# Small VectorE steps in other instruction forms, in a graph layer with a routed feed-forward network

**Profile.** How to read it: one execution, slowest core, us unless ns; L and a number is a source line. 1 busy time by engine, 2 the same in 40 slices (tenths; PEclk the granted TensorE clock), 3 DMA queues, 4 the chain that set the end, 5 groups by cost and what they waited for, 6 DMA issues and landing times.

```text
span 728.0 us, 10695 instructions
## 1 busy us (share of the span) xinstructions
PE 523.9 (72%) x3032; PEld 417.7 (57%) x3033; DVE 516.8 (71%) x1035; ACT 435.1 (60%) x837; POOL 466.8 (64%) x402
## 2 busy tenths in 40 slices
PE   0355357685888498857896699758984898489695
PEld 0044245473776368734874487537772687368575
DVE  3757567877686858895987688877877687957600
ACT  5562352267957587648764886469575966275162
POOL 6584355776579747984788668875787578856000
PEclk9977566796999789987998699969996899899989
DMA  8999999479964976599759975896669464237222
GB/s 274 283 246 262 256 364 292 152 167 317 260 188 100 255 239 187 141 229 222 208 161 209 221 213 154 172 280 180 181 157 204 104 193 114 62 93 199 59 80 72
DMA packets 156344, 141.00 MB, mean 194 GB/s; under 512 B 81611, under 2 KB 121716, under 8 KB 156276
## 3 DMA queue, kind: packets, MB, share of 16 engines
q1 hardware_dynamic: 136612, 107.92, 56.5%
q0 software_dynamic: 9984, 23.09, 12.9%
q10 hardware_dynamic: 9680, 9.21, 4.4%
HBM read 105.42 MB, written 17.86 MB: 169 GB/s over the span
## 4 chain that ended last, share of the span: by engine, by line
PE 33%; DVE 22%; ACT 15%; issue 11%; DMA 8%; DVEq 5%; POOL 2%; SPq 2%; ACTq 0%; POOLq 0%
PE slot_ps L920 11%; PE ffn_ps L1007 7%; DVE acc L1154 4%; PE ffn_ps L991 4%; DMA at<-mask 3%; ACT h L724 3%; PE ffn_ps L1017 3%; ACT mask L841 3%; ACT rank L753 2%; DVE score L1275 2%; ACT away L782 2%; ACT onehot L793 2%; DVE left_at L1185 2%; DVEq L1122 2%; PE ffn_ps L957 2%
## 5 line engine op out<-in xcount | busy, mean ns | idle before, releaser
L920 PE MATMUL slot_ps<-onehot,xsplit 128*128 128x512 f32 (+1 forms) x704 | 213.7, 430 | 60.2 <-DVE acc L1154 58.4
L1154 DVE TENSOR_TENSOR acc<-slot_ps,acc 128x896 f32<-128x896 f32 (+5 forms) x184 | 177.4, 969 | 108.8 <-PE slot_ps L920 108.0
L619 POOL DMA_INDIRECT gath<-feature_table,idx x200 | 206.0, 1030 | 67.5 <-issue 48.6
L920 PEld LDWEIGHTS slot_ps<-onehot,xsplit 128*128 128x128 f32 x704 | 135.6, 214 | 91.1 <-POOL onehot L635 38.8
L635 POOL TENSOR_SCALAR onehot<-rank,ranks 128x896 fp32r<-128x896 bf16 (+1 forms) x64 | 145.2, 2269 | 28.0 <-PE slot_ps L920 26.2
L1007 PE MATMUL ffn_ps<-hT,wst 128*128 128x128 f32 x1024 | 135.5, 285 | 5.7 <-ACT hT L741 4.1
L1007 PEld LDWEIGHTS ffn_ps<-hT,wst 128*128 128x128 f32 x1024 | 130.6, 199 | 12.4 <-issue 9.0
L741 ACT ACTIVATE hT<-ffn_ps,wst 128x128 f32<-128x128 f32 x256 | 80.7, 373 | 44.9 <-PE ffn_ps L1007 43.6
L753 ACT ACTIVATE rank<-prep_ps 128x448 bf16<-128x448 f32 x128 | 62.7, 548 | 34.4 <-PE prep_ps L1033 34.2
L841 ACT ACTIVATE mask<-adj_sb 128x1024 bf16<-128x1024 uint32 x56 | 58.0, 1049 | 26.5 <-DMA at<-mask 15.4
L793 ACT ACTIVATE onehot<-rank,ranks 128x896 fp32r<-128x896 bf16 x64 | 65.7, 1037 | 3.4 <-PE slot_ps L920 3.3
(11 more groups left out here) (162 smaller groups left out, 799.0 us busy)
## 6 DMA issues: line engine op xcount, KB each, us to landing
wst<-folded_weights SPq DMA_DIRECT2D x128, 257.0 KB, 3.2
adj_sb<-in_adj_dram SPq DMA_DIRECT2D x64, 512.0 KB, 6.6
folded_weights<-wst ACTq DMA_DIRECT2D x34, 256.0 KB, 6.5
hT<-in_L_ffn_Wr_dram SPq DMA_DIRECT2D x26, 256.0 KB, 8.2
xs<-in_x_dram SPq DMA_DIRECT2D x8, 512.0 KB, 4.2
feature_table<-xn SPq DMA_DIRECT2D x8, 512.0 KB, 5.0
x<-in_x_dram SPq DMA_DIRECT2D x8, 512.0 KB
out_dram<-h SPq DMA_DIRECT2D x16, 256.0 KB, 2.5
```

Of the source, the lines that this page charges most:

```text
L619: pool.indirect_dma_start(gath[:, j, :], None, tables[b], bass.IndirectOffsetOnAxis(ap=idx[:, b % 2, 0, j:j + 1], axis=0)).then_inc(signal ...
L920: mm = pe.matmul(slot_ps[n % 2][:, c0:c1], rows, onehot[:, unit(n), c0:c1], start=(part == 0), stop=(part == PARTS - 1))
L1154: dve.tensor_tensor(acc[:, f % 2, 0:cols], slot_ps[n % 2][:, 0:cols], acc[:, f % 2, 0:cols], ALU.max).then_inc(s_max, 1)
```

**Old kernel.**

- median of 3 runs: 725.66 us (723.13 to 726.55)
- the profiled execution: 729.86 us
- its span in the trace: 728.0 us
- busy: TensorE matmul, VectorE, GpSimd, ScalarE: 523.9, 516.8, 466.8, 435.1 us
- share of the span: 72%, 71%, 64%, 60%
- chain that ended last: TensorE, VectorE, ScalarE, issue, DMA: 33%, 22%, 15%, 11%, 8%
- mean granted TensorE clock: 0.867 of full speed

**Reference program.**

```python
# x: 8 x 1024 x 128 float32; adj: 8 x 1024 x 1024 int32, sparse
# _L0_gnn_ref, S = 25
scores = jnp.where(A != 0, -arange(N), -inf)        # the neighbours with the lowest indices first
vals, idx = jax.lax.top_k(scores, S)
agg = max over the valid ones of X[idx]             # and of 0 where degree <= S
out = relu(concatenate([X, agg]) @ W + b)
# _L0_ffn_ref: 64 tiles of 128 tokens, 16 experts, one shared expert, 2 layers
h = relu(x @ Wi.T + bi)
for l in range(2):
    h = relu(h @ Ws[l].T + bs[l] + h @ Wr[l, route].T + br[l, route] + h)
return h @ Wo.T + bo

x = x + _L0_gnn_ref(adj, _layernorm(x), gnn_W, gnn_b)
x = x + _L0_ffn_ref(_layernorm(x), route_id, Wi, bi, Wr, br, Ws, bs, Wo, bo)
```

**Patch.** Newton's step for the reciprocal square root takes four instructions instead of five, and its reciprocal is kept in a free stretch of PSUM. The seven list comparisons become one over a broadcast, with `place` in PSUM. The two scalars of other `tensor_scalar` steps become one scalar and one tensor (`scalar_tensor_tensor`): the spreads, and the totals, whose constants are in a new tile `edge`. The two maxima of the hub's last piece become one instruction, and the gathers wait for its result instead of for the first maximum. The tables of positions are written in another way, with the same positions.

```diff
+        edge = sb("edge", [ROWS, 2])
+        inverse = prep_f[1][:, FREE0:FREE0 + 2 * IT].rearrange("p (a t) -> p a t", a=2)
@@ gpsimd, at the start
+            pool.memset(edge[:, 0:1], 0.0).then_inc(s_places, 1)
+            pool.memset(edge[:, 1:2], -float(NONE)).then_inc(s_places, 1)
@@ gather
                 if j == HALF * part and b > 0:
-                    pool.wait_ge(reduced, b)
+                    pool.wait_ge(s_redA if part == 0 else s_hub, b)
@@ vector
-            def newton_rstd(out_r, v, sd, tmp):
-                r, e = tmp[:, 0], tmp[:, 1]
+            def newton_rstd(out_r, v, sd, r, e):
                 step(dve.reciprocal(r, sd))
-                step(dve.tensor_tensor(e, r, r, ALU.mult))
-                step(dve.tensor_tensor(e, e, v, ALU.mult))
-                step(dve.tensor_scalar(e, e, -0.5, 1.5, ALU.mult, ALU.add))
-                step(dve.tensor_tensor(out_r, r, e, ALU.mult))
+                step(dve.tensor_tensor(e, r, v, ALU.mult))
+                step(dve.scalar_tensor_tensor(out=e, in0=r, scalar=-0.5, in1=e, op0=ALU.mult, op1=ALU.mult))
+                step(dve.scalar_tensor_tensor(out=out_r, in0=e, scalar=1.5, in1=r, op0=ALU.add, op1=ALU.mult))
@@ keep_left
-                step(dve.tensor_scalar(left_spread[:, :], left_top[:, :], 0.0, lane[:, 0:1], ALU.is_equal, ALU.mult))
+                step(dve.scalar_tensor_tensor(out=left_spread[:, :], in0=left_top[:, :], scalar=0.0,
+                                              in1=lane[:, 0:1].to_broadcast([P, 8]), op0=ALU.is_equal, op1=ALU.mult))
@@ left, at LIST_AT
-                    step(dve.scalar_tensor_tensor(out=place[:, :], in0=flag[:, :], scalar=-float(UNLISTED),
+                    place = small[:, 3 * TT + 2 + NG:4 * TT + 2 + NG]
+                    step(dve.scalar_tensor_tensor(out=place, in0=flag[:, :], scalar=-float(UNLISTED),
                                                   in1=small[:, 2 * TT:3 * TT], op0=ALU.mult, op1=ALU.add))
-                    for t in range(TT):
-                        ins = dve.tensor_scalar(listed[:, t, :], number[:, :], place[:, t:t + 1], None, ALU.is_equal)
+                    ins = dve.tensor_tensor(listed, number[:, :].unsqueeze(1).to_broadcast([P, TT, P]),
+                                            place.unsqueeze(2).to_broadcast([P, TT, P]), ALU.is_equal)
@@ count
-                step(dve.tensor_scalar(empty[:, :], totals[:, :], NONE - 0.5, -float(NONE), ALU.is_ge, ALU.mult))
+                step(dve.scalar_tensor_tensor(out=empty[:, :], in0=totals[:, :], scalar=NONE - 0.5,
+                                              in1=edge[:, 1:2].to_broadcast([ROWS, P]), op0=ALU.is_ge, op1=ALU.mult))
                 step(dve.tensor_tensor(counts[:, 1, :], empty[:, :], totals[:, :], ALU.add))
-                dve.tensor_scalar(counts[:, 0, :], counts[:, 1, :], caps[:, 0:1], 0.0, ALU.subtract, ALU.max
-                                  ).then_inc(s_counts, 1)
+                dve.scalar_tensor_tensor(out=counts[:, 0, :], in0=counts[:, 1, :], scalar=caps[:, 0:1],
+                                         in1=edge[:, 0:1].to_broadcast([ROWS, P]), op0=ALU.subtract, op1=ALU.max
+                                         ).then_inc(s_counts, 1)
@@ rows_to_gather
-                dve.tensor_scalar(spread[:, :], top[:, h, 0:TOPK], 0.0, lane[:, 0:1], ALU.is_equal, ALU.mult)
+                dve.scalar_tensor_tensor(out=spread[:, :], in0=top[:, h, 0:TOPK], scalar=0.0,
+                                         in1=lane[:, 0:1].to_broadcast([P, TOPK]), op0=ALU.is_equal, op1=ALU.mult)
@@ reduce_half, the last piece
-                    larger(half_max[:, :], gath[:, 13, :], half_max[:, :]).then_inc(s_redB, 1)
                     if b > 0:
                         dve.wait_ge(s_nT, 3 * b)
-                    dve.tensor_scalar(hub[:, h, :], half_max[:, :], floor[:, b % 2, h:h + 1], None,
-                                      ALU.max).then_inc(s_hub, 1)
+                    dve.scalar_tensor_tensor(out=hub[:, h, :], in0=gath[:, 13, :], scalar=floor[:, b % 2, h:h + 1],
+                                             in1=half_max[:, :], op0=ALU.max, op1=ALU.max).then_inc(s_hub, 1)
```

More of the change, by code:

```diff
@@ L67 @@
 DVE_HOT = [q for q in FOLDS if q not in ACT_HOT and q not in POOL_HOT]
+ACT_AHEAD = 5
+POOL_AHEAD = 5
+DVE_AHEAD = 4
 AWAYS = 1
@@ L115, in gnn_ffn_program @@
[L115 to L121, removed]
+    MASK_AT = [[0, 1, 2, 3, 4, 5, 6], [1, 2, 3, 4, 7, 9, 10]]
+    STATS_AT = [29, 35, 37, 41]
+    NORM_AT = [2, 7]
@@ new lines, in gnn_ffn_program @@
+    STD_AT = [2, 7]
+    NEWTON_AT = [3, 8]
+    XN_AT = [[3, 4, 5, 6], [11, 13, 14, 16]]
+    HI_AT = [7, 18]
+    RANK_PE = [[8, 9, 10, 11, 12, 13, 14, 15], [16, 18, 20, 22, 28, 32, 37, 38]]
+    RANK_ACT = [[8, 9, 10, 11, 12, 13, 14, 15], [16, 18, 20, 22, 28, 32, 37, 38]]
+    TOP_AT = [[8, 9, 10, 11, 12, 13, 14, 15], [11, 13, 17, 20, 21, 22, 25, 27]]
+    ROWS_AT = [16, 28]
+    ADJ_NEXT_AT = [9, 12]
+    REDUCE_AT = [[26, 27, 36, 37], [14, 24, 31, 34]]
+    SUM_AT = [4, 6]
+    SUM_STATS_AT = [5, 7]
@@ L122, in gnn_ffn_program @@
+    H0_AT = [9, 11]
+    XT_PE = 0
+    XT_ACT = 0
+    HUBT_PE = 1
+    HUBT_ACT = 1
+    GNN_AT = [2, 3, 4, 5]
+    TURN_PE = [12, 13]
+    TURN_ACT = [12, 13]
+    W_PE = [14, 15, 16, 17]
+    W_ACT = [14, 15, 16, 17]
+    LAYER_PE = [[19, 20, 21, 22, 23, 24, 25, 26], [27, 28, 29, 30, 31, 32, 33, 34]]
+    LAYER_ACT = [[19, 20, 21, 22, 23, 24, 25, 26], [27, 28, 29, 30, 31, 32, 33, 34]]
+    OUT_AT = [36, 39]
+    Y_AT = [37, 40]
     VERDICT_AT = 24
     SPLIT_AT = 20
-    GATHER_AT = {29: [0], 30: [1], 32: [2], 33: [3], 35: [4], 36: [5], 38: [6], 39: [7], 41: [8], 42: [9]}
@@ L383, in gnn_ffn_program, with at @@
         block = ctx.enter_context(nc.Block())
+        def at(table, p):
+            return [i for i, place_ in enumerate(table) if place_ == p]
         def positions():
@@ L494, in _ @@
                         load_x(s + 1)
-                    if p == TOP_AT[s > 0][0] + 1 and s + 1 < B:
+                    if p == ADJ_NEXT_AT[s > 0] and s + 1 < B:
                         sp.wait_ge(s_mask, s * TT + TT)
@@ L527, in _ @@
                 if 0 <= k < B:
-                    if p - 1 in LAYER_AT[0]:
-                        i = LAYER_AT[0][p - 1]
+                    for i in at(LAYER_ACT[0], p - 1):
                         e = sp.value_load(route[0:1, k * IT + i:k * IT + i + 1], min_val=0, max_val=NE)
@@ L533, in _ @@
                                      ).then_inc(s_w[i], 16)
[L534 to L539, removed]
+                    if k + 1 < B:
+                        for i in at(LAYER_ACT[1], p - 1):
+                            sp.wait_ge(s_r[1], k * IT + i + 1)
+                            load_expert(k + 1, i)
+                    for g in at(Y_AT, p):
                         sp.wait_ge(s_y, 2 * k + g + 1)
@@ L611, in gather @@
             def gather(b, j):
-                part, signal, reduced = (0, s_gathA, s_redA) if j < HALF else (1, s_gathB, s_redB)
+                part, signal = (0, s_gathA) if j < HALF else (1, s_gathB)
                 if j == 0:
@@ L672, in _ @@
                     left_rows(s - 1)
-                if 1 <= s <= B and p in LEFT_GATHER_AT:
-                    left_gather(s - 1, LEFT_GATHER_AT[p])
+                if 1 <= s <= B:
+                    for j in at(LEFT_GATHER_AT, p):
+                        left_gather(s - 1, j)
                 if 1 <= s <= B and p == LEFT_LO_AT:
@@ L678, in _ @@
                     split(s)
-                for b, where in ((s, GATHER_AT), (s - 1, GATHER_NEXT)):
-                    if b == 0:
-                        where = GATHER_FIRST if s == 1 else {}
+                for late in range(2):
+                    b = s - late
                     if 0 <= b < B:
-                        for j in where.get(p, []):
+                        for j in at(GATHER_AT[b > 0], p + NP * late):
                             gather(b, j)
@@ L715, in finish @@
                                    ACT.Copy).then_inc(s_nTc, 1)
-                if p in H0_AT:
-                    g = H0_AT[p]
+                for g in at(H0_AT, p):
                     if k > 0:
@@ L726, in finish @@
                     ins.then_inc(s_h0, 1)
-                if p in TURN_AT:
-                    g = TURN_AT[p]
+                for g in at(TURN_ACT, p):
                     act.wait_ge(s_h0T, 2 * k + g + 1)
@@ L731, in finish @@
                                    ffn_ps[1 - g][:, :], ACT.Copy).then_inc(s_h0c, 1)
-                for g, j in W_AT.get(p, []):
+                for i in at(W_ACT, p):
+                    g, j = divmod(i, 2)
                     act.wait_ge(s_in, 4 * k + 2 * g + j + 1)
@@ L736, in finish @@
                 for l in range(L):
-                    if p in LAYER_AT[l]:
-                        i = LAYER_AT[l][p]
+                    for i in at(LAYER_ACT[l], p):
                         act.wait_ge(s_l[l], k * IT + i + 1)
@@ L745, in prepare @@
```

(65 more changed lines are left out.)

79 lines of the change are left out of this document (30 added, 49 removed).

**Predicted.** No single engine was taken to bound the kernel. Of 31 us freed on VectorE, 20 us lay on the chain (Newton and list); a little over half, 11.5 us, was kept, giving 714 us, between 704 and 722 us.

**Outcome.** New time over old: 0.969, so faster.

| | before | changed |
|---|---|---|
| median | 726.11 us (723.13 to 728.87, 4 runs) | 703.26 us (699.98 to 709.07, 4 runs) |
| ratio | | 0.969, 95% interval 0.965 to 0.973 |
| span in the trace | 728.0 us | 703.7 us |
| VectorE busy | 516.8 us | 500.7 us |
| TensorE busy, mean granted clock | 523.9 us, 0.867 | 521.4 us, 0.877 |

The change took 22.8 us off, twice the 11.5 us that were forecast, and 703.26 us lies just under the range of 704 to 722 us. Later runs gave 709.2 and 707.7 us for the changed kernel, where the kernel before took 731.7 and 729.6, so the difference is 22 us each time.

A forecast was written before the change was run, and what follows sets the result against it.

The forecast's parts named there:

- the discount: Of 20 us freed on the chain in eight rounds, a little over half counts, 11.5 us; other waits take the rest.
- the chain: Chain of waits, 33% on TensorE and 22% on VectorE; only Newton and list counted on it, 2.5 us a round.
- Newton's term: Newton step: falls from 1.50 to 0.17 us, one step of about 0.25 us goes; 1.6 us a round.
- The way to slower: List at half the fold's rate, 2.2 us a round, Newton's stall on the next step: about 730 us; slower chance 0.04.
- VectorE's freed time: All edited VectorE steps together: 3.9 us less a round, 31 us in eight rounds.

**Why the prediction was wrong.**

**The main cause.** The change made the kernel 22.8 us faster (726.11 to 703.26 us) because small VectorE steps, on which TensorE and ScalarE wait, stand still for less time beside GpSimd's work, and because a few steps are fewer or shorter. Put into the kernel before alone, the Newton edit brought 12.3 us, the single list comparison 7.8 us, hub and spreads 7.0 us and the totals 0.9 us, which is within the noise.

**The step that failed: the discount.** The prediction counted 20 us of freed time on the chain and kept a little over half, 11.5 us, because other waits would come back. It argued that from the engines' shares of the span. The shares say nothing of a stage: in the first of the five stages into which VectorE's folds cut a round, where list and Newton stand, TensorE is busy for 9.6 of 18 us and waits for VectorE. The single list comparison alone brought 7.8 us, where its own saving (15.8 to 8.7 us in all rounds) is 7.1. In the first pair of traces the list lost 7.1 us in place, Newton's stretch up to the shift 5.7, the hub 4.0 and the left spread 1.9, an estimated 19 us in all; the kernel lost 22.8, so by this estimate nothing was taken back on the whole. Waits are shown to come back at one place, with the totals: the 1.0 us that they free at the end of a round is waited at the start of the next, since the products there wait for the copied hub. The totals alone changed nothing (ratio 0.999).

**The chain was read too narrowly.** The prediction put Newton and the list on it and nothing else, so hub and spreads counted for nothing; they brought 7.0 us. The left spread was on the chain, with 0.94 us in a round where it stalls and 0.17 us in the new form, and its stage fell from 20.0 to 19.2 us there. The spreads were put at 0.2 us a round together, by their means. The hub's new instruction alone brought 2 to 4 us.

**Newton's term was right in its total by luck.** The prediction let its stall vanish, 1.6 us a round or 13 us in eight, and alone the edit did bring 12.3 us. But the stall moved to the shift, the next instruction with all inputs in SBUF (1.37 us, 0.17 before), and the stretch lost 0.4 to 0.5 us in seven of eight rounds and 1.9 in one. The rest came mostly behind it: after its wait for this stretch TensorE works at a granted clock of half, 1.2 GHz, and with the Newton edit alone that phase ended earlier, so that the stage behind took 17.5 us at 0.73 instead of 18.4 to 19.0 us at 0.67 to 0.69. Why it ends earlier is not settled. In the changed kernel this gain was absent, with 18.5 to 18.9 us in 14 of 15 middle rounds. The changed kernel with the old Newton step took 709.7 us, no more than with the new one (709.2 us on another chip), but in its trace the old step escaped the stall in four of eight rounds; where it stalled the round took 76.8 to 76.9 us, against 75.1 to 76.2.

**The way to slower was half right.** It needed a list at half the fold's rate and Newton's stall on the next step. The stall did go there; the list ran at the fold's rate, 1.09 us in every round. With `place` in SBUF the same instruction stalled in two of eight rounds, to 2.35 us, and the kernel took 716.5 us, 7 us more than with `place` in PSUM on another chip; the two stalls are 2.5 us of that.

**VectorE's freed time was overcounted, against the discount.** The terms sum to 3.8 us a round, not 3.9, so some 31 us were to go from VectorE; its busy time fell by 16.1 us, since stalls went on to the shift (1.8 to 11.3 us in all) and partly to the onehots (means of 0.68 to 1.01 us and 0.62 to 0.94) and the left score (1.22 to 1.49). The two errors pull in opposite directions. Over rounds 2 to 6 the kernel before took 77.2 us a round in two traces and the changed one 75.0 in three; with the new forms in the first two rounds alone it gained 6.1 us, with them in the others alone 18.8 us.

**Two kinds of round.** Here are two rounds of one trace of the changed kernel, both after a wait of 1.46 us of TensorE for the hub. One keeps half the clock for some microseconds: four products take 1.84 us, the shift comes late, just ahead of GpSimd's onehot, and takes 1.32 us. First TensorE's line, then VectorE's:

```profile
453.52 1.84 PE L927 MATMUL slot_ps<-onehot,xsplit 128*128 128x512 f32 x4
```

```profile
466.75 1.32 DVE L1252 SCALAR_TENSOR_TENSOR shift<-mv,rstd 128x16 f32<-128x16 f32 x1
```

In the other they take 1.05 us at full clock, and the shift is through before GpSimd's onehot begins (541.08 against 543.01 us):

```profile
529.15 1.05 PE L927 MATMUL slot_ps<-onehot,xsplit 128*128 128x512 f32 x4
```

```profile
541.08 0.18 DVE L1252 SCALAR_TENSOR_TENSOR shift<-mv,rstd 128x16 f32<-128x16 f32 x1
```

The first stage takes 18.38 us in one and 15.32 in the other, the round 76.2 and 71.4 us. How many rounds of the quick kind an execution meets may be why runs of one kernel fall into two groups (696 to 702 and 708 to 712 us); none of the three traces of the changed kernel (executions of 705.4, 709.5 and 711.8 us) is of the lower group, so that is not shown. With the shift fed from PSUM, so that it cannot stall, the kernel took 697.2 us, 12.0 us less than the changed one on the same chip. Three of five middle rounds of its trace were of the quick kind, at 71.1 to 72.0 us; one whose shift began just ahead of the onehot, and did not stall, took 75.8 us all the same.

**What stays open.** Which of stall, arrival and clock sets the kind of a round was not separated. That the new totals cost time is not shown: with the old totals the changed kernel's median was 7 us lower on one chip (700.2 against 707.7 us), but both kernels have runs near 698 and near 711 us there, and one round of each takes 75.1 us. With the stall-free shift they cost none (697.2 us with them, 698.1 without, on two chips).

**What to carry to other kernels.**

Look through the timeline for small instructions that take four to nine times their usual time on the same shape, and see what GpSimd does beside them; then free the whole dependent chain, not one step, since here a stall taken off one instruction was inherited by the next with all its inputs in SBUF. Do not discount a gain by the engines' shares of the span: ask of the stage who waits for the step. Where it is TensorE, its phase at half clock may end earlier too, as it did with the Newton edit alone; where nobody waits, as for the totals here, the gain is nothing. And before calling an edit worthless in company, look in the trace whether the stall that it removes happened at all.

**What the runs showed of the hardware.**

A VectorE tensor_scalar from SBUF that began 1.6 us into a GpSimd tensor_scalar waited for its end (0.94 instead of 0.23 us). The Trainium skill, "SBUF — State Buffer", section "Who interferes with whom", has tensor_scalar among the operations that can take the port pair shared with GpSimd; the trace agrees with it.

An instruction with two tensors from SBUF behaved otherwise than I had expected. Begun 0.3 to 0.4 us ahead of GpSimd's onehot it stalled by about 1.2 us (shift 1.37 us, list comparison 2.34 us); begun 1.2 or 1.6 us into one it did not (1.09 us, left spread 0.17 us). The same section lets a VectorE instruction with two SBUF inputs contend with a GpSimd instruction that reads SBUF; the traces agree for the start of the onehot and not for its middle. With one input in PSUM neither stalled at the same distance (0.16 us; 1.09 us, begun 0.36 us ahead).

The small steps that stalled at the onehot's start ended at one point, 1.05 us into it: shifts begun 0.66 us ahead (1.71 us), 0.32 us ahead (1.37 us) and 0.06 us behind its start (1.00 us), and also the old Newton step, a tensor_scalar begun 0.45 us ahead (1.50 us). A shift begun 0.71 us ahead was not held (0.18 us). A step with one input in PSUM was not held there: the last Newton step of the changed kernel, begun 0.57 us ahead, took 0.17 us. In the round with two stalls the first, a tensor_tensor, ended there too, and the tensor_scalar behind it was held until the onehot's end (1.46 us). GpSimd's spans are rough, so the distances are estimates from these traces.
